# Expert layers in 47 blocks of 128 slots, with the slots as the stationary operand of the first layer

**Profiler page.** One profiled execution on the slowest core, in us unless ns is written; L12 is line 12 of the kernel. 1 busy time (PEld: TensorE's weight loads), 2 busy tenths in 40 slices (PEclk: granted clock), 3 DMA queues, 4 the chain that ended last, 5 costly groups with the idle time before them and its releaser, 6 DMA issues.

```text
span 1249.1 us, 11021 instructions
## 1 busy us (share of the span) xinstructions
PE 661.5 (53%) x2666; PEld 524.6 (42%) x2666; DVE 726.1 (58%) x1781; ACT 419.7 (34%) x1058; POOL 784.9 (63%) x835
## 2 busy tenths in 40 slices
PE   0630343455335643465435643365447579999990
PEld 0520232244223432344324432244336558888880
DVE  6611476558665775558655775558677853333325
ACT  3550243144323443144423443144421532222210
POOL 5577777777777777777777777777710025555540
PEclk9975657787678766777677776776777579999995
DMA  8564434344444434444344444443491212222217
GB/s 281 177 119 108 110 106 109 109 111 110 107 110 110 110 107 108 109 111 110 107 111 110 111 107 109 109 111 106 118 357 44 84 34 69 76 72 72 68 59 254
DMA packets 79451, 143.95 MB, mean 115 GB/s; under 512 B 22337, under 2 KB 50467, under 8 KB 79267
## 3 DMA queue, kind: packets, MB, share of 16 engines
q0 software_dynamic: 39664, 110.31, 31.9%
q1 hardware_dynamic: 37147, 30.44, 8.0%
q10 hardware_dynamic: 2584, 2.56, 0.6%
HBM read 126.48 MB, written 17.40 MB: 115 GB/s over the span
## 4 chain that ended last, share of the span: by engine, by line
POOL 50%; PE 19%; issue 18%; DVE 6%; DMA 2%; PEld 1%; ACT 1%; PEldq 1%; DVEq 0%; POOLq 0%
POOL ring L529 49%; PE psum L731 7%; PE psum L745 7%; PE psum L592 1%; POOL ring L501 1%; PEld psum L641 1%; PEldq L643 1%; PE psum L719 1%; PE psum L683 1%; DVE acc L1479 1%; DVE acc L1480 1%; ACT ring L882 1%; PE psum L674 1%; DMA ring<-in_dst,ring 1%; DMA h_tab<-ring 1%
## 5 line engine op out<-in xcount | busy, mean ns | idle before, releaser
L529 POOL DMA_INDIRECT ring<-h_tab,srcP x664 | 630.8, 950 | 204.6 <-issue 201.9
L641 PE MATMUL psum<-ring,shared 128*128 128x260 f32 x1328 | 387.0, 448 | 450.5 <-DVE acc L1118 391.9
L641 PEld LDWEIGHTS psum<-ring,shared 128*128 128x128 f32 x1328 | 284.1, 222 | 540.2 <-DVE acc L1118 407.4
L826 ACT ACTIVATE shared<-iota_f,Dcol 128x128 f32<-128x128 f32 x664 | 202.0, 386 | 29.6 <-PEq L643 29.5
L1205 DVE TENSOR_TENSOR ring<-ring,psum 128x2048 f32<-128x2048 f32 x83 | 189.8, 2287 | 2.8
L844 ACT ACTIVATE Ex<-Z 128x128 f32<-128x128 f32 x21 | 6.5, 309 | 516.8 <-DVE Z L1172 516.8
L1118 DVE TENSOR_TENSOR acc<-acc,psum 128x260 f32 x332 | 140.0, 422 | 59.7 <-PEq L643 24.2
L1140 DVE STREAM_TRANSPOSE TB<-ring 128x128 f32<-128x128 f32 x21 | 8.5, 403 | 226.4 <-DMA ring<-h_tab,srcP 226.3
L540 POOL DMA_INDIRECT ring<-z_tab,ring x54 | 52.5, 972 | 116.4 <-DVEq L1418 100.3
L549 POOL DMA_INDIRECT ys_tab<-shared,ring x54 | 53.9, 998 | 85.5 <-DVE shared L1438 77.2
L928 ACT ACTIVATE RS_all<-psum,tail_consts 128x256 f32<-128x256 f32 x108 | 45.2, 470 | 158.0 <-PE psum L731 158.0
(11 more groups left out here) (293 smaller groups left out, 620.5 us busy)
## 6 DMA issues: line engine op xcount, KB each, us to landing
ring<-h_tab,srcP POOLq DMA_INDIRECT x664, 2.8
ring<-in_L_ffn_W SPq DMA_DIRECT2D x16, 512.0 KB, 11.0
h_tab<-ring SPq DMA_DIRECT2D x10, 260.0 KB, 2.6
ring<-in_x SPq DMA_DIRECT2D x1, 2432.0 KB
z_tab<-ring SPq DMA_DIRECT2D x2, 1024.0 KB, 4.4
ring<-ys_tab SPq DMA_DIRECT2D x4, 512.0 KB, 9.0
ring<-ys_tab ACTq DMA_DIRECT2D x4, 512.0 KB, 9.6
out<-acc SPq DMA_DIRECT2D x4, 512.0 KB
```

Source lines behind the costliest of these rows:

```text
L529: pool.indirect_dma_start(out=ring[:, t % RING, :], out_offset=None, in_=h_tab, in_offset=bass.IndirectOffsetOnAxis(ap=srcP[:, t:t + 1], a ...
L641: pe.matmul(sums[G_at % NSUM][:, 0:MW], dst_oh[:, n % OHB, 2 * g + r, :], ring[:, t % RING, :], start=(r == 0), stop=(r == 1))
L826: last = act.activation(dst_oh[:, n % OHB, k, :], iota_f[:, :], ACT.Square, scale=-1.0, bias=Dcol[:, t:t + 1])
```

**Old kernel.**

| what | value |
|---|---|
| time, median of 3 runs | 1252.16 us (1251.83 to 1253.8) |
| span of the profiled execution | 1249.1 us |
| median less that span | 3.1 us |
| PE, DVE, ACT, POOL busy over the span | 53%, 58%, 34%, 63% |
| expert stage, first layer 1 to PE's last matmul | about 1018.7 to 1216.4 us |

**Computes.**

```python
# per node: xn = layernorm(x) * gamma + beta, 256 wide
logits = xn @ Wr + br                      # 8 experts
top_vals, top_idx = top_k(logits, 2); w = softmax(top_vals)
for e in range(8):                         # W1[e]: 256 x 512, W2[e]: 512 x 256
    h = gelu(xn @ W1[e] + b1[e])
    y_e = h @ W2[e] + b2[e]
    y = y + y_e * w_full[..., e, None]     # zero unless e is one of the node's two
x = x + y
```

**Patch.** Blocks have 128 slots (`BS` = 128, `BM` is gone), and there are 47 of them. In layer 1 the turned slots become the stationary operand and the expert's weights move, 512 columns at a time, read straight from `w1_all` at the expert's place (a register); `pick_w1` is gone. The result now stands with slots on the partitions. DVE copies it out of PSUM (`rows_copy`, a new operation of 512 columns), PE turns it with four transposes (`hidden_T`), and ACT's gelu reads the turned result. PE's order becomes layer_1(j+2), slots_T(j+3), hidden_T(j+1), layer_2(j). A block has one fetch and one put; there are 8 fetch buffers and 4 output buffers. DVE's and ACT's loops over blocks are written out. Sizes that hang on `BS` follow: the table has 47 columns, the granules of the counts number 20 for 10.

```diff
-    BS = 256
-    BM = BS // P
+    BS = P
...
-    NH = NBLK * BM
+    NH = NBLK
...
-        XB = 4
+        XB = 8
+        YB = 4
...
-                for m in range(BM):
-                    pool.indirect_dma_start(
-                        out=xs_in[:, u, m, :], out_offset=None, in_=z_tab,
-                        in_offset=bass.IndirectOffsetOnAxis(ap=node_ix[:, BM * j + m:BM * j + m + 1], axis=0))\
-                        .then_inc(xs_got[u], 16)
+                pool.indirect_dma_start(
+                    out=xs_in[:, u, :], out_offset=None, in_=z_tab,
+                    in_offset=bass.IndirectOffsetOnAxis(ap=node_ix[:, j:j + 1], axis=0)).then_inc(xs_got[u], 16)
...
             def layer_1(j):
                 u = j % 2
+                expert[j] = pe.value_load(blk_e[0:1, j:j + 1], min_val=0, max_val=NE - 1)
                 pe.wait_ge(xsT_copied, KF * (j + 1))
-                pe.wait_ge(w1_picked, j + 1)
+                if j >= 2:
+                    pe.wait_ge(rows_copied, j - 1)
+                for k in range(KF):
+                    last = pe.matmul(bank[2 + u][:, 0:HID], xsT[:, u, k, :],
+                                     w1_all[:, bass.ds(expert[j], 1), k * HID:(k + 1) * HID]
+                                     .rearrange("p e h -> p (e h)"),
+                                     start=(k == 0), stop=(k == KF - 1))
+                last.then_inc(l1_done, 1)
+
+            def hidden_T(j):
+                u = j % 2
+                pe.wait_ge(rows_copied, j + 1)
                 if j >= 2:
                     pe.wait_ge(gelu_done, FC * (j - 1))
                 for c in range(FC):
-                    for k in range(KF):
-                        last = pe.matmul(bank[2 + 2 * u + c // 2][:, c % 2 * BS:(c % 2 + 1) * BS],
-                                         w1_now[:, u, k, c * P:(c + 1) * P], xsT[:, u, k, :],
-                                         start=(k == 0), stop=(k == KF - 1))
-                    if c % 2:
-                        last.then_inc(l1_done, 1)
+                    last = pe.transpose(bank[4 + u][:, c * P:(c + 1) * P], h_rows[:, u, c * P:(c + 1) * P],
+                                        ident[:, :])
+                last.then_inc(hT_done, 1)
...
+            slots_T(2)
+            layer_1(1)
+            hidden_T(0)
             for j in range(NBLK):
+                if j + 2 < NBLK:
+                    layer_1(j + 2)
+                if j + 3 < NBLK:
+                    slots_T(j + 3)
                 if j + 1 < NBLK:
-                    layer_1(j + 1)
-                if j + 2 < NBLK:
-                    slots_T(j + 2)
+                    hidden_T(j + 1)
                 layer_2(j)
...
+            def rows_copy(j):
+                u = j % 2
+                v.wait_ge(l1_done, j + 1)
+                if j >= 2:
+                    v.wait_ge(hT_done, j - 1)
+                v.tensor_copy(h_rows[:, u, :], bank[2 + u][:, 0:HID]).then_inc(rows_copied, 1)
...
+            turned_copy(0)
+            turned_copy(1)
+            rows_copy(0)
+            turned_copy(2)
+            rows_copy(1)
+            for j in range(NBLK):
                 if j + 2 < NBLK:
-                    v.wait_ge(l1_done, FC // 2 * (j + 1))
-                    pick_w1(j + 2, j % 2)
-                    turned_copy(j + 2, j % 2)
-                add_b2(j, j % 2, j // 2)
+                    rows_copy(j + 2)
+                if j + 3 < NBLK:
+                    turned_copy(j + 3)
+                add_b2(j)
```

More of the change, by code:

```diff
@@ L235, in gat_moe_kernel @@
         e_less = late(NE)
-        gran = late(EG)
         n_blk, n_incl, n_excl = late(NE), late(NE), late(NE)
@@ L247, in gat_moe_kernel @@
         raw_off = late(NB * NE).rearrange("p (b e) -> p b e", e=NE)
+        gran = late(EG)
         n_cmp = late(NE * EG).rearrange("p (e g) -> p e g", e=NE)
@@ L270, in over_x @@
             return a
-        w1_now = over_x(2 * KF * HID).rearrange("p (u k h) -> p u k h", u=2, k=KF)
-        XB = 4
-        xs_in = over_x(XB * BM * F).rearrange("p (u m f) -> p u m f", u=XB, m=BM)
+        XB = 8
+        YB = 4
+        xs_in = over_x(XB * F).rearrange("p (u f) -> p u f", u=XB)
         xsT = over_x(2 * KF * BS).rearrange("p (u k n) -> p u k n", u=2, k=KF)
+        h_rows = over_x(2 * HID).rearrange("p (u h) -> p u h", u=2)
         hT = exA_flat[:, 0:2 * FC * BS]\
             .rearrange("p (u c n) -> p u c n", u=2, c=FC)
-        y_out = shared[:, 0:2 * BM * F].rearrange("p (u m f) -> p u m f", u=2, m=BM)
+        y_out = shared[:, 0:YB * F].rearrange("p (u f) -> p u f", u=YB)
         OUT_SET = 4
@@ L335, in gat_moe_kernel @@
             sem(n) for n in ("gap_ready", "gap_exp", "mask_ready", "ranks_done", "pos_ready"))
-        x1_made, w1_in, w2_in, w1_picked = (sem(n) for n in ("x1_made", "w1_in", "w2_in", "w1_picked"))
+        x1_made, w1_in, w2_in = (sem(n) for n in ("x1_made", "w1_in", "w2_in"))
         xs_got = [sem(f"xs_got{u}") for u in range(XB)]
@@ L339, in gat_moe_kernel @@
             sem(n) for n in ("xsT_done", "xsT_copied", "l1_done", "gelu_done", "l2_done", "y_ready"))
-        y_put = [sem(f"y_put{u}") for u in range(2)]
+        rows_copied, hT_done = sem("rows_copied"), sem("hT_done")
+        y_put = [sem(f"y_put{u}") for u in range(YB)]
         yA_in = [sem(f"yA_in{n}") for n in range(NB // OUT_SET)]
@@ L460, in _ @@
                 sp.dma_start(rows_of(z_tab, 0, lo, hi), xn1[:, lo:hi, :]).then_inc(z_stored, 16)
-            sp.wait_ge(y_put[0], 16 * BM * ((NBLK + 1) // 2))
-            sp.wait_ge(y_put[1], 16 * BM * (NBLK // 2))
+            for u in range(YB):
+                sp.wait_ge(y_put[u], 16 * ((NBLK - u + YB - 1) // YB))
             for n in range(NB // OUT_SET):
@@ L538, in fetch_slots @@
                     pool.wait_ge(xsT_done, j - XB + 1)
-                for m in range(BM):
-                    pool.indirect_dma_start(
-                        out=xs_in[:, u, m, :], out_offset=None, in_=z_tab,
-                        in_offset=bass.IndirectOffsetOnAxis(ap=node_ix[:, BM * j + m:BM * j + m + 1], axis=0))\
-                        .then_inc(xs_got[u], 16)
+                pool.indirect_dma_start(
+                    out=xs_in[:, u, :], out_offset=None, in_=z_tab,
+                    in_offset=bass.IndirectOffsetOnAxis(ap=node_ix[:, j:j + 1], axis=0)).then_inc(xs_got[u], 16)
             def put_slots(j):
-                u = j % 2
                 pool.wait_ge(y_ready, j + 1)
[L548 to L552, removed]
+                pool.indirect_dma_start(
+                    out=ys_tab, out_offset=bass.IndirectOffsetOnAxis(ap=dest_ix[:, j:j + 1], axis=0),
+                    in_=y_out[:, j % YB, :], in_offset=None).then_inc(y_put[j % YB], 16)
             pool.wait_ge(where_ready, 1)
@@ L710, in _ @@
                 pe.matmul(bank[7], ones[:, :], xn1.rearrange("p b f -> p (b f)")[:, 0:512], start=True, stop=True)
+            expert = {}
             def slots_T(j):
                 u = j % 2
-                pe.wait_ge(xs_got[j % XB], 16 * BM * (j // XB + 1))
+                pe.wait_ge(xs_got[j % XB], 16 * (j // XB + 1))
                 if j >= 2:
@@ L717, in slots_T @@
                 for k in range(KF):
-                    for m in range(BM):
-                        last = pe.transpose(bank[u][:, k * BS + m * P:k * BS + (m + 1) * P],
-                                            xs_in[:, j % XB, m, k * P:(k + 1) * P], ident[:, :])
+                    last = pe.transpose(bank[u][:, k * P:(k + 1) * P], xs_in[:, j % XB, k * P:(k + 1) * P],
+                                        ident[:, :])
                 last.then_inc(xsT_done, 1)
@@ L729, in layer_1 @@
                 for c in range(FC):
-                    for k in range(KF):
-                        last = pe.matmul(bank[2 + 2 * u + c // 2][:, c % 2 * BS:(c % 2 + 1) * BS],
-                                         w1_now[:, u, k, c * P:(c + 1) * P], xsT[:, u, k, :],
-                                         start=(k == 0), stop=(k == KF - 1))
-                    if c % 2:
-                        last.then_inc(l1_done, 1)
+                    last = pe.transpose(bank[4 + u][:, c * P:(c + 1) * P], h_rows[:, u, c * P:(c + 1) * P],
+                                        ident[:, :])
+                last.then_inc(hT_done, 1)
             def layer_2(j):
                 u = j % 2
-                e = pe.value_load(blk_e[0:1, j:j + 1], min_val=0, max_val=NE - 1)
                 pe.wait_ge(gelu_done, FC * (j + 1))
@@ L742, in layer_2 @@
                     pe.wait_ge(y_ready, j - 1)
[L743 to L748, removed]
+                for c in range(FC):
+                    last = pe.matmul(bank[6 + u][:, 0:F], hT[:, u, c, :],
+                                     w2_all[:, bass.ds(expert[j], 1), c, :].rearrange("p e f -> p (e f)"),
+                                     start=(c == 0), stop=(c == FC - 1))
                 last.then_inc(l2_done, 1)
```

(37 more changed lines are left out.)

**Outcome.** Faster: a run takes 0.8% less time than it did.

The changed kernel takes 1241.85 us (median of 4 runs, 1241.53 to 1242.5), the kernel before 1252.72 in the same rounds: a ratio of 0.992, with an interval of 0.9909 to 0.9932. Forecast were 1242.7 us and a span of 1239.6; the span is 1239.7. Of the 10.9 us between the medians 9.4 lie between the two spans (1249.1 and 1239.7). The forecast had taken 3.1 us from span to median over from the kernel before; with the change it is 2.2, which is why the median came 0.9 us under the forecast.

A forecast was written before the change was run, and what follows sets the result against it. PE's work was taken to bound the expert stage. Stream -5.2, start -2.8 and end -1.5 sum to -9.5 us, from 1252.2 to 1242.7 us (span 1249.1 to 1239.6); range 1239.5 to 1248.0.

The forecast's parts named there:

- The 512-column price (0.430): Layer 1 on PE: a 512-column f32 instruction is spaced 0.430 us, so width buys no rate.
- The -5.2: PE's stream from first layer 1 to last layer 2: 192.4 us instead of 197.5, put as 5.2 us less.
- -24 for the padding: Within PE's stream: 6016 slots instead of 6912 save about 24 us of matmuls.
- +19 for all added transposes: Within PE's stream: 282 transposes in place of 108 give 19 us back.
- -2.8 forecast: Before the stream: first layer 1 at 1015.9 instead of 1018.73, 2.8 us earlier.
- PE's register load ... nothing: PE's register load moves ahead of layer 1, where PE waits for DVE anyway, so it costs nothing.
- -1.5 forecast: After the stream: one put and a 256-column addition make the end 3.20 us instead of 4.74, 1.5 less.
- PE waiting for DVE: Rival: three DVE operations between layer 1s make PE wait each block; 0.1 us costs 4.7, so 1247.4; 11 in 100.
- The clock: Rival: more transposes lower PE's granted clock in the expert stage, 1264 or 1279 us; 5 in 100.
- The loads do hide: Rival judged: loads of the 174 added transposes don't hide on PE, +6 us, so 1248.7; 4 in 100.
- The early start came: Rival judged: early start doesn't come, first layer 1 stays near 1018.7, so 1245.5 us; 12 in 100.

The follow-up runs named there:

- experiment 2: The changed kernel with the four transposes of the hidden rows issued twice, ten transposes a block instead of six: 1262.67 us, ratio 1.0091 to the kernel before.
- experiment 8: The kernel of experiment 1 with 54 blocks computed instead of 47, the 6912 slots of the kernel before: 1251.4 us, ratio 1.0 to the kernel before.
- experiment 1: The changed kernel's 128-slot blocks, but layer 1 with weights as the stationary operand again and no hidden turn: 1225.9 us, ratio 0.9793 to the kernel before.
- experiments 2 to 5: The changed kernel with hidden rows turned twice, layer 1 in 256-column halves, one or two more DVE copies a block: 1262.67, 1242.89, 1241.89, 1268.89 us.
- experiment 6: The changed kernel with PE's first register load moved ahead of its wait for the first slots: 1240.43 us, ratio 0.9914 to the kernel before.
- experiment 7: Experiment 1 and experiment 6 together, with PE's first two register loads moved ahead: 1223.8 us, ratio 0.9784 to the kernel before.

**Why the prediction was right.**

*What bounds the stage, and the stream.* 4.10 us a block and 192.4 us to PE's last matmul were forecast; 4.10 and 192.6 came (1015.77 to 1208.36), 192.73 to DVE's last bias addition. The 512-column price (0.430) and the transposes whose loads hide (0.109), both read from a neighbouring row, hold: the four wide instructions take 1.72 us, and experiment 2 measures the transposes again. The -5.2 is slightly off by its own lengths, which differ by 5.1 (197.5 and 192.4); 192.73 - 197.76 = -5.0 came.

The two sides of that sum, -24 for the padding and +19 for all added transposes, can't be measured one by one, since the runs divide the way differently. From the kernel before to experiment 8 (narrow instructions, same slots) the stretch grows by 3.7 us, from there to experiment 1 (seven blocks fewer) it shrinks by 26.1, and from there to the changed kernel (the swap of sides) it grows by 17.4: -5.0 in all. The direction of both sides is shown, and that the padding is what gains.

*The start.* -2.8 forecast, 18.52 - 21.26 = -2.74 came, but by another way, and that the two agree so closely is luck. By the forecast the fillers end last, 17.2 us after the first table operation (1014.7 - 997.47), and DVE's copies for the first block then hold layer 1 until 18.4. The fillers ended earlier: the first fetch was issued 13.48 us after that operation (forecast 13.7, before 14.17), and the clock rose earlier (the row below; before, the mean was 0.74 two us later), so that the fillers took 5.82 us and not 6.26. PE then stood idle for 0.78 us until the second block's slots had landed: the data ended last, not the fillers. In experiments 2 to 5 the fillers took 6.0 to 6.1 us, and the first layer 1 still came 18.46 to 18.52 us after the first table operation.

Behind the second pair of transposes came the step that was wrong: "PE's register load ... nothing". In the first block PE has nothing queued, so the load is in the open; experiment 6 takes 0.5 us of it back, experiment 7 0.7. Without it the start would have come some 0.6 us ahead of the forecast (17.84 in experiment 7); the load filled nearly all of that. In all other blocks PE stays busy across it, as forecast. The stretch of the changed kernel in which the clock rose:

```profile
1011.00:1013.00 2.00, 2.00 (x4) 0.72 (x3) 0.00 (x0) 0.00 (x0) 1.62 (x2) 0.71 0.26 66
```

*The end.* -1.5 forecast, 3.23 - 4.63 = -1.40 to the loads.

*The rivals.* PE waiting for DVE: the spare time was put at 0.3 to 0.8 us (0.56 by its sum) and is about 0.6; one more copy is free, two cost 27 us. So the rival's mechanism is real, and its threshold lies one DVE operation away. The clock: the granted clock was 1.00 with 16% of PE's time in transposes and with 24%. What held it at 0.50 from 960 to 980 us stays open; no run tells the transposes there from the narrow matmuls. The rule of the Trainium skill named there (TensorE: Matmul & The Clock Gate, Part 4: PE-mode transpose), that the full clock doesn't engage for transposes, is not borne out for transposes between matmuls: 0.109 us each at a granted 1.00. The loads do hide. The early start came.

**What to carry to other kernels.**

When one engine is full for a whole stage, sum its instructions by spacing, not by duration; here that gave the stream within 0.3 us. Split such a change into its halves: seven blocks' worth of padding was 26 us, at a price per slot nearly 2% higher, and the swap of sides that came with it cost 17, so the small blocks alone are the better kernel (1225.9 us, and 1223.8 with the register loads moved). An equal total can hide two differences: compare stage by stage, as in experiment 8. Ahead of making a step longer on an engine with much idle time, measure the loop through it: DVE at 62% busy made PE wait.

**What was not expected of the hardware.**

- A full f32 load of 128 x 128 hides behind 128 moving columns: 16 such instructions took 1.78 us, 0.111 each, although the profile gives each load 0.19 us. So the records of neighbouring loads overlap, and a load's duration is not its price. The same work in four wide matmuls with slots as the loaded side took 1.72 us, 3% less.
- A register load on PE delayed the start of the stream by 0.5 to 0.7 us when nothing was queued (0.99 against 0.49 us ahead of the first layer 1 in experiment 6, 0.97 against 0.27 in experiment 7), and nothing shows of it when PE is full. The profile put that wait down to DVE.
